# Normed attention: the reciprocal-root chain with its mean and work value in PSUM columns

### What is the reference?

```python
def _rmsnorm(x, w):
    xf = x.astype(jnp.float32)
    var = jnp.mean(xf * xf, axis=-1, keepdims=True)
    return (xf * jax.lax.rsqrt(var + EPS)).astype(x.dtype) * w
q = (hidden_states @ Wq.T).reshape(bsz, q_len, H, HD).transpose(0, 2, 1, 3)
k = (cross_attention_states @ Wk.T).reshape(bsz, kv_len, KVH, HD).transpose(0, 2, 1, 3)
v = (cross_attention_states @ Wv.T).reshape(bsz, kv_len, KVH, HD).transpose(0, 2, 1, 3)
q = _rmsnorm(q, q_norm_w)
k = jnp.repeat(k, GROUPS, axis=1)
v = jnp.repeat(v, GROUPS, axis=1)
k = _rmsnorm(k, k_norm_w)
scores = jnp.einsum('bhqd,bhkd->bhqk', q, k) * scale
scores = scores + attention_mask[:, :, :, :kv_len]
probs = jax.nn.softmax(scores.astype(jnp.float32), axis=-1).astype(q.dtype)
out = jnp.einsum('bhqk,bhkd->bhqd', probs, v)
out = out.transpose(0, 2, 1, 3).reshape(bsz, q_len, H * HD)
return out @ Wo.T
```

### Which lines change?

The mean (`mean`) and the work value (`work`) of the chain move from the SBUF tensors `nw_v` and `nw_t` to columns 0 to 7 and 8 to 15 of the PSUM bank `heado`, in the normed attention alone. The chain's shared helper, which the layer norms use too, multiplies in another order, y * arg first and then by -0.5 and y, so that no instruction of it reads y twice. As the columns lie in `heado`, VectorE starts a chain only after its low part of the head before has been read (a wait on its own counter), and TensorE's next product into `heado` waits for the chain's last Newton instruction.

```diff
@@ dve_rsqrt
             for n in range(3):
-                dve.scalar_tensor_tensor(tmp, y, -0.5, y, ALU.mult, ALU.mult).then_inc(newton, 1)
+                dve.tensor_tensor(tmp, y, arg, ALU.mult).then_inc(newton, 1)
                 dve.wait_ge(newton, base + (3 * n + 1))
-                dve.tensor_tensor(tmp, tmp, arg, ALU.mult).then_inc(newton, 1)
+                dve.scalar_tensor_tensor(tmp, tmp, -0.5, y, ALU.mult, ALU.mult).then_inc(newton, 1)
                 dve.wait_ge(newton, base + (3 * n + 2))
                 dve.scalar_tensor_tensor(y, tmp, 1.5, y, ALU.add, ALU.mult).then_inc(newton, 1)
                 dve.wait_ge(newton, base + (3 * n + 3))
@@ beside the helpers of the attention
+        def newton_calls(g, j):
+
+            return 5 * g + (3, 4, 6, 7)[j] if not is_last_group(g) else 5 * g + (3, 4, 5, 5)[j]
@@ attention_pe, step
                     m.wait(pe, "tfree", n + 1)
                     m.wait(pe, "low", unit(g, j, half))
+                    if A.normed and half == 0:
+                        m.wait(pe, "newton", 9 * newton_calls(g, j))
@@ attention_dve
-            def rms(g, j, what):
-
+            def rms(g, j, what, lows=0):
+
+                m.wait(dve, "low", lows)
                 c = rms_call(g, j, what)
                 dst = rk if what == "k" else rq
                 m.wait(dve, "squared", 2 * c + 2)
-                dve.tensor_scalar(nw_v[:, :], sumsq[:, :], 1.0 / P, EPS, ALU.mult, ALU.add).then_inc(m["meaned"], 1)
+                mean, work = heado[:, 0:B], heado[:, B:2 * B]
+                dve.tensor_scalar(mean, sumsq[:, :], 1.0 / P, EPS, ALU.mult, ALU.add).then_inc(m["meaned"], 1)
                 m.wait(dve, "meaned", c + 1)
-                dve_rsqrt(dve, dst[:, :], nw_v[:, :], nw_t[:, :], m["shifted"], m["newton"], c)
+                dve_rsqrt(dve, dst[:, :], mean, work, m["shifted"], m["newton"], c)
@@ attention_dve, step
                 for n in turned_for_sums(A, g, j):
-                    rms(*n)
+                    rms(*n, lows=2 * (GH * g + j) + 2)
@@ attention_dve, start
             if A.normed:
+                dve.wait_ge(ln_low, 8 * ln_no(A.stage) + B)
                 rms(0, 0, "k")
                 make_diagonals()
```

### Where does the old version spend its time?

The page is one execution under the profiler, slowest core; times in us unless marked ns, Lnnn a source line. Parts: engine busy times, 40 slices in busy tenths (PEclk is TensorE's granted clock), DMA queues, the critical chain, the costliest instruction groups (busy, mean ns, idle before and its releaser), DMA issues.

```text
span 3324.1 us, 46870 instructions
## 1 busy us (share of the span) xinstructions
PE 3033.0 (91%) x15712; PEld 2531.9 (76%) x15712; DVE 1893.4 (57%) x3688; ACT 1047.8 (32%) x3497; POOL 990.5 (30%) x835
## 2 busy tenths in 40 slices
PE   5989999999989978799988888889879999999899
PEld 4778888888878856678777767667767888888687
DVE  7444444444452277678756666665776444454644
ACT  2222222222222235422243333333322333333322
POOL 3324242424232144333232121221214232232121
PEclk9999999999999988799989889899999999999999
DMA  3111111111111110011010010110002111110111
GB/s 98 41 41 41 40 40 40 40 40 40 34 51 45 31 33 20 24 32 38 30 36 30 19 32 16 32 32 16 16 23 61 36 35 32 32 38 29 35 45 48
DMA packets 68098, 119.62 MB, mean 36 GB/s; under 512 B 7713, under 2 KB 13217, under 8 KB 67601
## 3 DMA queue, kind: packets, MB, share of 16 engines
q1 hardware_dynamic: 67986, 118.17, 11.8%
HBM read 116.04 MB, written 2.10 MB: 36 GB/s over the span
## 4 chain that ended last, share of the span: by engine, by line
PE 45%; DVE 14%; ACT 2%; issue 2%; DVEq 0%; POOL 0%; ACTq 0%
PE proj L382 17%; PE outp L382 14%; PE heado L871 4%; PE score L841 2%; DVE nw_t L409 2%; PE turn L864 2%; DVE nw_t L411 1%; DVE pbuf L1054 1%; PE heado L1691 1%; DVE tbuf L1855 1%; PE outp L1691 1%; PE score L1314 1%; DVE x L1107 1%; DVE acts L1130 1%; ACT acts L981 1%
## 5 line engine op out<-in xcount | busy, mean ns | idle before, releaser
L382 PE MATMUL outp<-w_out,acts 128*128 128x512 f32 x3288 | 867.6, 409 | 53.4 <-DVE x L1107 41.9
L382 PE MATMUL proj<-xnT,w_in 128*128 128x512 f32 x3288 | 785.0, 394 | 12.1 <-ACT sq L950 5.7
L382 PEld LDWEIGHTS outp<-w_out,acts 128*128 128x128 f32 x3288 | 609.1, 193 | 183.9 <-DVE x L1107 46.9
L382 PEld LDWEIGHTS proj<-xnT,w_in 128*128 128x128 f32 x3288 | 615.8, 189 | 144.8 <-ACT sq L950 6.8
L382 PE MATMUL proj<-ctxT,w_kv 128*128 128x512 f32 x2304 | 555.1, 398 | 22.2 <-ACT big L914 18.1
L382 PEld LDWEIGHTS proj<-ctxT,w_kv 128*128 128x128 f32 x2304 | 432.4, 190 | 126.7 <-ACT big L914 26.4
L646 POOL TENSOR_TENSOR w_out<-ring,consts 128x512 fp32r<-128x512 f32 x96 | 105.3, 1096 | 1036.3 <-PE outp L382 1036.3
L1107 DVE TENSOR_TENSOR x<-x,outp 128x512 f32<-128x512 f32 x384 | 261.9, 684 | 211.4 <-PE outp L382 211.0
L917 DVE COPY big<-proj 128x512 f32<-128x512 f32 x136 | 93.8, 690 | 381.5 <-PE proj L382 381.4
L1130 DVE TENSOR_TENSOR acts<-heado,acts 128x512 fp32r<-128x512 f32 x192 | 132.7, 691 | 179.7 <-ACT acts L981 179.7
L871 PEld LDWEIGHTS heado<-ptbuf,big 128*128 128x128 f32 x1536 | 205.1, 195 | 34.7 <-ACT ptbuf L979 18.9
(11 more groups left out here) (239 smaller groups left out, 4089.2 us busy)
## 6 DMA issues: line engine op xcount, KB each, us to landing
ring<-in_L_wq SPq DMA_DIRECT2D x96, 256.0 KB, 2.7
ring<-in_L_wo SPq DMA_DIRECT2D x96, 256.0 KB, 2.7
ring<-in_F_in SPq DMA_DIRECT2D x52, 256.0 KB, 2.6
ring<-in_L_wk SPq DMA_DIRECT2D x48, 256.0 KB, 2.7
ring<-in_L_wv SPq DMA_DIRECT2D x48, 256.0 KB, 3.7
ring<-in_F_out SPq DMA_DIRECT2D x41, 256.0 KB, 2.7
x<-in_x SPq DMA_DIRECT2D x2, 1024.0 KB, 7.4
ring<-in_ctxT SPq DMA_DIRECT2D x8, 256.0 KB, 4.8
```

The costliest lines, as they stand in the source:

```text
L382: mm = pe.matmul(bank_ap, w_ap(a, c), rhs(b, c), start=first and c == 0 and n == 0, stop=last and c == chunks - 1 and n == len(PASSES) - 1)
```

### What were the times without the change?

| | before |
|---|---|
| time, median of 3 | 3330.9 us |
| profiled execution | 3325.88 us |
| its span | 3324.1 us |
| TensorE (PE) busy | 3033.0 us, 91% |
| TensorE weight load (PEld) busy | 2531.9 us, 76% |
| VectorE (DVE) busy | 1893.4 us, 57% |
| ScalarE (ACT) busy | 1047.8 us, 32% |
| GpSimd (POOL) busy | 990.5 us, 30% |
| 1650 to 2430 us: PE, DVE, POOL busy | 657.35, 512.57, 183.30 us |
| 1650 to 2430 us: granted TensorE clock | 0.92 |

### What was expected?

TensorE sets the normed attention's pace, idle about 123 us, partly waiting on VectorE's chains. Gains of 79 us, less PSUM access and moved stretching, left about 67: 3264 us, 3242 to 3300 eight times in ten.

### Did it help?

The kernel now needs 2.3% less time.

The changed kernel takes 3253.15 us (median of 4 runs, 3251.45 to 3253.95) against 3330.8 us before (median of 4 runs): a ratio of 0.9767, 95% interval 0.9753 to 0.9781, or 77.65 us less. The profiled executions have spans of 3249.6 and 3324.1 us, 74.5 us apart.

What follows compares the result with a forecast made beforehand.

Steps and rivals of the forecast that it cites:

- The cause: Normed attention's chain: 8-column instructions take 0.96 to 1.2 us instead of 0.17 to 0.18 with both operands in SBUF during GpSimd's splits.
- The 90 us of stretching: Excess time of the chain's instructions in the normed attention over about 0.17 us each; nearly all was taken as removed.
- The shift to the diagonals: Some stretching was to move to the diagonals, which keep two sides in SBUF; no separate size given.
- the one to the normalisation of the probabilities: Some stretching was to move to the normalisation, which keeps two sides in SBUF; no separate size given.
- The wait for the residual add: TensorE's wait behind the first slow chain of each four-head group, averaging 5.1 us; 5 us gained in each of eight groups.
- the place where a query chain and a key chain run in a row: Second slow place per four-head group, ending in the diagonals: path about 5 us shorter, counted as 4.9 in eight groups.
- the sum: Eight groups times (5 + 4.9) us gained, less PSUM's longer access and moved stretching, leaving about 67 us.
- TensorE's new wait for the chain ahead of `heado`: In the normed attention, said to stay short of binding because a projection of 5.8 us stands between.
- the 79 us of the sum: Gain on the normed attention's path from both slow places: eight groups of heads times (5 + 4.9) us.
- The price of PSUM: Longer access of 0.02 to 0.04 us on some 480 dependent instructions, perhaps half on the path: 5 to 10 us lost.

### Why was the prediction right?

It said 3264 us, 3242 to 3300, and a clear gain; measured were 3253.15 us.

- **The cause was named rightly.** The prediction said that instructions on 8 columns are slow because both of their operands lie in SBUF while GpSimd splits weights. So it was: such an instruction of the chain, started beside a split, was held until the split ended: mean 499 ns for the first product, where 167 is its own time. The proof is threefold. With mean and work value put back into SBUF, and all else of the change kept, the kernel took 3327.51 us, as before (ratio 0.9997, 0.9988 to 1.0007). With the work value alone in PSUM it took 3282.14 us, and only the instructions with both sides or both inputs in SBUF were slow (397 and 639 ns, the others 166 to 175), all 63 of them that started beside a split and none of the others. With GpSimd's splits cut to 8 columns, the kernel took 3222.27 us without the change and 3221.77 us with it: the gain exists only beside long splits. The rule is narrower than "both operands in SBUF": reciprocals and reductions from SBUF to SBUF kept their 0.17 and 0.69 us beside the same splits.
- **The 90 us of stretching were sized rightly.** The chain's groups sum to 170.1 us before and 81.3 us after, 88.8 us less, where the prediction said 90. All of VectorE is busy 82.5 us less; 4.1 us of the difference went to the diagonals (13.3 to 17.4 us), which keep both sides in SBUF, and some 2 us lie in other instructions. The shift to the diagonals was foreseen; the one to the normalisation of the probabilities didn't come (27.9 us before and after).
- **One place in two was as forecast.** The wait for the residual add, put at 5 us in each of eight groups of heads, fell from 40.6 to 4.4 us: seven of its eight times are gone, and the last, at the end of the attention, went from 5.4 to 4.4. At the place where a query chain and a key chain run in a row, the sum took 4.9 us in each of eight groups, 39 us. TensorE waited for the key's diagonals in six groups only, and there 4.5 us each were gained (28.6 to 1.4). The wait for the normed keys just behind them grew by 5.6 us (19.6 to 25.2): VectorE's work between the two is as long as before, but TensorE's eight matmuls between them take 1.16 us where they took 2.08, and what they save is spent waiting. So 21.6 us of idle time were had there, not 39. TensorE's new wait for the chain ahead of `heado`, said not to bind, stands in no row of its waits.
- **The term that failed is TensorE's clock, which the sum left out.** From the first to the last chain of the attention (757.0 us before, 668.7 after) its idle time fell by 63.8 us, less than the 79 us of the sum, and its busy time by 24.5 us, at a granted clock of 0.98 against 0.92. With the idle waits gone, many of the slow matmuls behind them went too: in the kernel before, six matmuls took 2.93 us after an idle time of 5.5 us, where six take 1.63 us a few microseconds later, without one.
- **The price of PSUM was wrong.** The sum took off 5 to 10 us for a longer access to PSUM; no run shows such a term. The chain's instructions take 162 to 174 ns in PSUM and 167 to 178 ns in SBUF with GpSimd's splits cut to 8 columns, both started every 0.20 us: the price is nil. A table of the Trainium skill (VectorE: DVE Perf Modes, section on the TRN2 errata) gives a PSUM source 62 cycles more than an SBUF one; the measurement here doesn't show it (the chain's integer subtraction takes 166 ns from PSUM to SBUF, 172 from SBUF to SBUF), and decides.
- **10 us were given back behind the changed stage.** From the last chain on, the kernel before and four further variants that were run need 899.7 to 900.2 us, the changed kernel 910.0. In the feed-forward with a mixture of experts, right behind the attention, it ran 96 matmuls in 20.73 us that take 11.44 us in the kernel before, at the lower level of the clock (shown further below). The change alone doesn't bring it: the changed kernel with GpSimd's splits cut to 8 columns doesn't have it. Why the changed kernel does is open. The sum had no such term.
- **How the terms add up.** Forecast was 79 us of waits less some 12 us for PSUM and moved stretching, 67 us. The two traces show 63.8 us of idle time and 24.5 us of busy time gained from the first to the last chain, 10.2 us lost behind it and 3.6 us ahead of it (a part that differs by as much between other variants, with the change and without): 74.5 us. The good agreement is in part misses that cancel.

The Trainium skill (SBUF — State Buffer, section Who interferes with whom) says that a VectorE instruction with two SBUF inputs contends with a GpSimd instruction that reads SBUF, and one with at most one SBUF input outside the two-port modes does not; `tensor_scalar` is among the instructions that can enter these modes. The run with the work value alone in PSUM agrees in its times: 397 ns for y times y, 639 ns for the mean, a `tensor_scalar` from SBUF to SBUF, 174 ns for the product of a PSUM and an SBUF input. That the mean ran in a two-port mode no run shows.

### What carries over to other kernels?

Look for tiny VectorE instructions whose mean is well over their minimum while GpSimd works, and compare them by operand place in one timeline: those held end when GpSimd's instruction ends. Held here were `tensor_scalar` from SBUF to SBUF and `tensor_tensor` and `scalar_tensor_tensor` with two SBUF inputs; reciprocals and reductions were not. A few spare PSUM columns for the intermediate values of a dependent chain free it, here at no cost per instruction, if every instruction keeps one side in PSUM and no more than one input in SBUF (the same tensor read twice counts as two). When a change removes idle time of TensorE, count the slow matmuls behind each long wait as well, and leave room for the clock in later stages.

### What did the runs show that was not expected?

The matmuls of the mixture of experts, the feed-forward behind the changed attention, fall into the clock's lower level in one variant of six. The timeline of the changed kernel (start us, us, engine, line, tiles, shape, count, idle time before):

```profile
2385.48 1.11 PE L479 MATMUL turn<-consts,tbuf 128*128 128x128 f32 x4 [6.18 <-DVE tbuf L462]
...
2388.81 20.73 PE L382 MATMUL proj<-w_in,xnT 128*128 128x136 f32 x96
```

And of the kernel before:

```profile
2468.61 1.11 PE L479 MATMUL turn<-consts,tbuf 128*128 128x128 f32 x4 [7.55 <-DVE tbuf L462]
...
2471.93 11.44 PE L382 MATMUL proj<-w_in,xnT 128*128 128x136 f32 x96
```

Both come from an idle time (6.18 and 7.55 us) with slow transposes. In the kernel before the 96 matmuls run at the upper level (2.4 GHz) with weight loads of 192 ns; in the changed kernel at the lower one (1.2 GHz) from first to last, with weight loads of 333 ns and a granted clock of 0.62 between 2380 and 2400 us. The idle time ahead is even the shorter of the two. The traces part before it: after an earlier idle time of the same length the transposes are slow in the changed kernel,

```profile
2374.33 1.10 PE L479 MATMUL turn<-consts,tbuf 128*128 128x128 f32 x4 [2.11 <-DVE tbuf L462]
```

and not in the kernel before:

```profile
2457.46 0.66 PE L479 MATMUL turn<-consts,tbuf 128*128 128x128 f32 x4 [2.12 <-DVE tbuf L462]
```

The other variants, the changed kernel with splits of 8 columns among them, show 192 ns. The four runs of the changed kernel, with spans of 3249.6 to 3252.1 us, suggest that each of them had it, but only one was profiled. What decides which level a stage gets is open; no run was made to move it.
